# Pairs of heads scored in 64-row tiles over one key row, with the query rotated by token, in the first attention of a two-layer model

**Trace summary.** How to read it: one execution, slowest core, us unless ns; L and a number is a source line. 1 busy time by engine, 2 the same in 40 slices (tenths; PEclk the granted TensorE clock), 3 DMA queues, 4 the chain that set the end, 5 groups by cost and what they waited for, 6 DMA issues and landing times. The chain is left out here.

```text
span 2745.2 us, 52838 instructions
## 1 busy us (share of the span) xinstructions
PE 2229.8 (81%) x14997; PEld 1419.5 (52%) x15077; DVE 2001.7 (73%) x5929; ACT 1302.7 (47%) x2700; POOL 775.9 (28%) x1295
## 2 busy tenths in 40 slices
PE   3899999999999999999744399999999999832591
PEld 2777778778778778777622123322322223231360
DVE  4877777777777777777577598888888888375135
ACT  1555455555545545545412126666666666700350
POOL 3445454454444444444401400000000000002204
PEclk9999999999999999999866569999999999955795
DMA  3000000000000000000101231211212210030112
GB/s 111 7 12 11 9 6 11 11 5 11 11 5 11 11 5 11 11 5 11 34 23 34 60 46 19 33 21 23 31 19 29 26 19 1 3 140 15 43 44 66
DMA packets 96032, 68.79 MB, mean 25 GB/s; under 512 B 50752, under 2 KB 83008, under 8 KB 95296
## 3 DMA queue, kind: packets, MB, share of 16 engines
q1 hardware_dynamic: 88272, 60.82, 10.6%
q0 software_dynamic: 2048, 4.20, 0.5%
q10 hardware_dynamic: 5616, 2.56, 0.3%
HBM read 50.20 MB, written 16.94 MB: 24 GB/s over the span
## 5 line engine op out<-in xcount | busy, mean ns | idle before, releaser
L1461 DVE TENSOR_REDUCE cmax<-ps_q 128x1 f32<-128x512 f32 x1024 | 641.0, 682 | 94.6 <-PE ps_q L1350 92.5
L1315 ACT ACTIVATE pT<-ps_t 128x1024 f32<-128x1024 f32 x512 | 496.3, 1021 | 334.4 <-PE ps_t L1366 329.9
L460 ACT ACTIVATE pr<-ps_s,nmax 128x320 f32<-128x320 f32 x512 | 265.2, 523 | 498.3 <-DVE nmax L742 497.5
L1350 PE MATMUL ps_q<-ka,qa 96*128 96x512 bf16 x1024 | 378.3, 400 | 50.4 <-DMA ka<-parts_dram 31.8
L335 PE MATMUL ps_s<-KT,qT 128*128 (+1 forms) x2048 | 330.6, 290 | 0.0
L335 PEld LDWEIGHTS ps_s<-KT,qT 128*128 128x128 f32 x2048 | 304.7, 205 | 18.6 <-issue 10.6
L1366 PE MATMUL ps_t<-qa,ka 128*128 128x512 bf16 x945 | 288.3, 381 | 9.2 <-DMA qa<-mT 5.4
L1377 PE MATMUL ps_o<-pT,vg 128*32 128x512 f32 x2048 | 272.8, 605 | 0.4 <-ACT pT L1315 0.4
L567 POOL TENSOR_SCALAR pr<-pr,prec 128x320 f32<-128x320 f32 x512 | 270.5, 540 | 0.0
L1350 PEld LDWEIGHTS ps_q<-ka,qa 96*128 96x128 bf16 x1024 | 85.1, 97 | 358.5 <-DVE cmax L1461 267.6
L742 DVE TENSOR_REDUCE nmax<-ps_s 128x2 f32<-128x640 f32 x256 | 208.4, 814 | 66.8 <-PE ps_s L344 66.4
(11 more groups left out here) (248 smaller groups left out, 3470.3 us busy)
## 6 DMA issues: line engine op xcount, KB each, us to landing
qa<-parts_dram SPq DMA_DIRECT2D x144, 64.0 KB
ka<-parts_dram SPq DMA_DIRECT2D x144, 64.0 KB
gV<-gk_dram SPq DMA_DIRECT2D x66, 128.0 KB, 2.9
parts_dram<-part SPq DMA_DIRECT2D x16, 384.0 KB, 2.8
w<-in_w SPq DMA_DIRECT2D x2, 2048.0 KB, 10.3
xg<-xs_dram SPq DMA_DIRECT2D x40, 64.0 KB, 1.8
xs_dram<-zeros SPq DMA_DIRECT2D x39, 64.0 KB, 2.1
ys_dram<-yo ACTq DMA_DIRECT2D x39, 64.0 KB, 1.6
```

The lines of the kernel that those rows point to most:

```text
L460: e = act.activation(pr[:, p % 2, a * KEYS:(a + 1) * KEYS], ps_s[p % 2][:, a, 0:KEYS], ACT.Exp, bias=nmax[:, p % 2, a:a + 1], scale=1.0, a ...
L1315: act.activation(pT[:, step % 2, 2 * k:2 * k + 2, :], ps_t[k][:, :, :], ACT.Exp, scale=SCALE1).then_inc(t_exp, 1)
L1350: pe.matmul(ps_q[bank(s, (kind, c))][:, :], qa[0:FULL, hg, a, k * P:(k + 1) * P], ka[0:FULL, hg, a, h * 512:(h + 1) * 512], start=True, st ...
L1461: dve.tensor_reduce(cmax[:, a, k, h:h + 1], ps_q[bank(s, (kind, c))][:, :], AX.X, ALU.max, negate=True).then_inc(unit_read, 1)
```

**Timings so far.**

- median of 3 runs: 2749.15 us (2748.05 to 2756.35)
- the profiled execution: 2747.04 us, span 2745.2 us
- busy over the span: PE 2229.8 us (81%), DVE 2001.7 us (73%), ACT 1302.7 us (47%), POOL 775.9 us (28%)
- L335, local scores, PE, x2048: 330.6 us busy
- L344, segment scores, PE, x1024: 152.8 us busy
- L358, turning probabilities, PE, x1280: 203.5 us busy
- L331, masks, PE, x512: 161.6 us busy
- L742, maxima, DVE, x256: 208.4 us busy
- L665, centred keys, DVE, x528: 158.5 us busy
- L489, keys copied, ACT, x520: 195.5 us busy

**Task.**

```python
q  = rotary(x @ Wq) * 64 ** -0.5          # 4 x 1024 tokens, 16 heads of 64
kv = rotary(x @ Wkv)
lkv = layernorm(look_around(window(kv)))  # this window of 128 and the one before
pk = softmax(segments(kv) @ Wproj)        # segments of 16 tokens
gkv = layernorm(sum(segments(kv) * pk))   # 64 segment keys per sequence
sim = concat([q @ gkv.T, q @ lkv.T])      # 64 + 256 keys for each query, both masked
out = softmax(sim) @ concat([gkv, lkv]) @ Wout + bout
```

**Change tried.**

- Queries are projected by token (two products 512 wide with the unswapped weights), rotated by VectorE with the same tables as the keys, added by GpSimd, turned by TensorE a pair of heads at a time, and scaled in the copy by ScalarE.
- A pair's queries then fill 128 rows, head a in rows 64a to 64a+63, and its keys too. KT holds, for each pair, one row of segment, local and again segment keys (64 + 256 + 64), so that each head's 320 scores are one product of 64 rows. Pair 0 of a tile stays in two products, since its segment keys arrive late.
- ScalarE copies a turned group of keys with one instruction instead of four, and does one such copy, of keys or queries, in every pass.
- The segment part of the output product is split into two products 64 columns high.
- VectorE centres and scales keys with two instructions over 8 heads at once, instead of eight instructions over one head each.
- The ring of three key tiles becomes two alternating places, with masks to match. The tables wqs and csT are no longer loaded; wq, half of wqs in size, is.

```diff
 GLOB = (2 * P, 0)
 LOCAL = (0, NSEG)
-RING = 3
+KROW = 2 * P + 2 * NSEG
+KLOC = NSEG
+KSEG = (NSEG + 2 * P, 0)
+TURNS = 5
...
     cosn = sb("cosn", [P, WIN, DH])
     sinn = sb("sinn", [P, WIN, DH])
     masks = sb("masks", [P, WIN, 2, KEYS], BF16)
...
     ident = sb("ident", [P, P])
...
-    qT = sb("qT", [P, 2, H0, P])
-    KT = sb("KT", [P, H0, RING * P])
-    KG = sb("KG", [P, H0, NSEG])
...
+    rcq, rsq = sb("rcq", [P, H0, DH]), sb("rsq", [P, H0, DH])
...
+    qr = sb("qr", [P, H0, DH])
+    dif = sb("dif", [P, H0, DH])
...
-        def q(n, np_, quad):
-
-            if quad == 0:
+        def q(n, np_, half):
+            if half == 0:
                 pe.wait_ge(rot_products, 2 * n + 2)
             else:
-                pe.wait_ge(q_done, 4 * n + quad)
-            for k in range(4):
-                mm = pe.matmul(ps_r[:, k * P:(k + 1) * P], wqs[:, 4 * quad + k, :], xT[:, np_, :],
-                               start=True, stop=True)
-            mm.then_inc(q_ready, 1)
+                pe.wait_ge(q_products, 2 * n + 1)
+            pe.matmul(ps_r[:, :], xT[:, np_, :], wq[:, half * 512:half * 512 + 512],
+                      start=True, stop=True).then_inc(q_ready, 1)
...
+            pe.wait_ge(vst_done, 2 * n + j // 2 + 1)
             for k in range(2):
                 h = 4 * j + 2 * k
                 mm = pe.transpose(ps_k[:, k * P:(k + 1) * P], vst[:, h:h + 2, :].rearrange("p h d -> p (h d)"),
                                   ident[:, :])
-            mm.then_inc(keys_ready, 1)
+            mm.then_inc(turn_ready, 1)
+
+        def query_turn(n, j):
+            pe.wait_ge(qr_done, 2 * n + j // 2 + 1)
+            for k in range(2):
+                h = 4 * j + 2 * k
+                mm = pe.transpose(ps_k[:, k * P:(k + 1) * P], qr[:, h:h + 2, :].rearrange("p h d -> p (h d)"),
+                                  ident[:, :])
+            mm.then_inc(turn_ready, 1)
+
+        def side_turn(t, p):
+
+            pe.wait_ge(turn_copied, 8 * t + p + TURNS)
+            if p < 2:
+                keys_turn(t, 2 + p)
+            elif p == 2:
+                query_turn(t, 3)
+            elif p < 6:
+                query_turn(t + 1, p - 3)
+            else:
+                keys_turn(t + 1, p - 6)
...
-        def scores(t, par, p, slots, w):
-            if p % 2 == 0:
-                pe.wait_ge(kt_copied, 16 * t + 4 + 2 * p)
-            pe.wait_ge(q_done, 4 * (t + 1))
+        def scores(t, par, p, w):
+            if p in (0, 4, 6):
+                pe.wait_ge(turn_copied, 8 * t + TURNS + {0: 0, 4: 1, 6: 3}[p])
 
             if p >= 2 or not is_first(t):
                 pe.wait_ge(exp_done, PAIRS * t + p - 1)
             bank = ps_s[p % 2]
             for a in range(2):
-                h = 2 * p + a
                 pe.matmul(bank[:, a, 0:KEYS], identb[:, :], masks[:, bass.ds(w, 1), a, :].rearrange("p a k -> p (a k)"),
                           start=True, stop=False)
-                for k, slot in enumerate(slots):
-                    at = LOCAL[a] + k * P
-                    pe.matmul(bank[:, a, at:at + P], qT[:, par, h, :], KT[:, h, bass.ds(slot * P, P)],
...
-        def seg_scores(t, par, p):
-            bank = ps_s[p % 2]
-            if p == 0:
-                pe.wait_ge(kg_copied, t + 1)
             for a in range(2):
-                h = 2 * p + a
-                mm = pe.matmul(bank[:, a, GLOB[a]:GLOB[a] + NSEG], qT[:, par, h, :], KG[:, h, :], start=False, stop=True)
+                rows = slice(DH * a, DH * a + DH)
+                if p == 0:
+                    pe.matmul(bank[:, a, LOCAL[a]:LOCAL[a] + 2 * P], qT[rows, par, p, :],
+                              KT[rows, p, KLOC:KLOC + 2 * P], start=False, stop=False)
+                else:
+                    at = (KLOC, 0)[a]
+                    mm = pe.matmul(bank[:, a, 0:KEYS], qT[rows, par, p, :], KT[rows, p, at:at + KEYS],
+                                   start=False, stop=True)
+            if p:
+                mm.then_inc(scores_ready, 1)
+
+        def seg_scores(t, par):
+            bank = ps_s[0]
+            pe.wait_ge(kg_copied, t + 1)
+            for a in range(2):
+                rows = slice(DH * a, DH * a + DH)
+                mm = pe.matmul(bank[:, a, GLOB[a]:GLOB[a] + NSEG], qT[rows, par, 0, :],
+                               KT[rows, 0, KSEG[a]:KSEG[a] + NSEG], start=False, stop=True)
             mm.then_inc(scores_ready, 1)
 
-        def turn(t, p, keys=None):
+        def turn(t, p, side):
 
             if p or not is_first(t):
                 pe.wait_ge(p_copied, PAIRS * t + p)
-            if p in (0, 1, 6, 7):
-                pe.wait_ge(kt_copied, 16 * t + {0: 12, 1: 16, 6: 20, 7: 24}[p])
-            if keys is not None:
-                keys_turn(*keys)
...
-            pe.matmul(ps_o[:, at:at + P], gV[:, par, p, :], pT[:, 4 * P:5 * P], start=True, stop=False,
-                      skip_group_check=True)
+            for a in range(2):
+                pe.matmul(ps_o[DH * a:DH * a + DH, at:at + P], gV[:, par, p, a * DH:(a + 1) * DH], pT[:, 4 * P:5 * P],
+                          start=True, stop=False, skip_group_check=True)
             for s in range(2):
                 for a in range(2):
                     h = 2 * p + a
-                    mm = pe.matmul(ps_o[DH * a:DH * a + DH, at:at + P], V[:, (par + 1 + s) % 2, h * DH:(h + 1) * DH],
+                    mm = pe.matmul(ps_o[DH * a:DH * a + DH, at:at + P], V[:, s, h * DH:(h + 1) * DH],
                                    pT[:, (2 * a + s) * P:(2 * a + s + 1) * P], start=False, stop=(s == 1),
                                    skip_group_check=True)
             mm.then_inc(pv_done, 1)
...
-        def copy_keys(n, slot, j):
-
-
-            act.wait_ge(keys_ready, 4 * n + j + 1)
-            for a in range(2):
-                for to in range(2):
-                    act.activation(KT[DH * to:DH * to + DH, 4 * j + a:4 * j + 4:2, bass.ds(slot * P, P)],
-                                   ps_k[DH * a:DH * a + DH, :].rearrange("p (k t) -> p k t", k=2), ACT.Copy
-                                   ).then_inc(kt_copied, 1)
-
-
-        act.wait_ge(zeroed, 6)
+        def copy_turn(t, p, own, other):
+
+            act.wait_ge(turn_ready, 8 * t + p + TURNS + 1)
+            if 2 <= p < 6:
+                dst, scale = (qT[:, own, 6:8, :] if p == 2 else qT[:, other, 2 * p - 6:2 * p - 4, :]), DH ** -0.5
+            elif p < 2:
+                dst, scale = KT[:, 4 + 2 * p:6 + 2 * p, KLOC + own * P:KLOC + own * P + P], 1.0
+            else:
+                dst, scale = KT[:, 2 * p - 12:2 * p - 10, KLOC + other * P:KLOC + other * P + P], 1.0
+            act.activation(dst, ps_k.rearrange("p (k t) -> p k t", k=2), ACT.Copy, scale=scale).then_inc(turn_copied, 1)
...
+        def add_query(n, half):
+            pool.wait_ge(q_products, 2 * n + half + 1)
+            if not is_first(n):
+                pool.wait_ge(turn_ready, 8 * n - 6 if half == 0 else 8 * n)
+            hs = heads(half)
+            pool.tensor_tensor(qr[:, hs, :], rcq[:, hs, :], rsq[:, hs, :], ALU.add).then_inc(qr_done, 1)
...
-        def q_mult(n, np_, w, quad):
-            dve.wait_ge(q_ready, 4 * n + quad + 1)
-            dve.tensor_tensor(qT[:, np_, 4 * quad:4 * quad + 4, :], ps_r[:, :].rearrange("p (h t) -> p h t", h=4),
-                              csT[:, bass.ds(w * P, P)].unsqueeze(1).to_broadcast([P, 4, P]),
-                              ALU.mult).then_inc(q_done, 1)
+        def rotate_query(n, w, half):
+            dve.wait_ge(q_ready, 2 * n + half + 1)
+            if not is_first(n):
+                dve.wait_ge(qr_done, 2 * n)
+            hs = heads(half)
+            r = ps_r[:, :].rearrange("p (h d) -> p h d", h=8)
+            c = cosn[:, bass.ds(w, 1), :].to_broadcast([P, 8, DH])
+            h = DH // 2
+            s0 = sinn[:, bass.ds(w, 1), 0:h].to_broadcast([P, 8, h])
+            s1 = sinn[:, bass.ds(w, 1), h:DH].to_broadcast([P, 8, h])
+            dve.tensor_tensor(rcq[:, hs, :], r, c, ALU.mult)
+            dve.tensor_tensor(rsq[:, hs, 0:h], r[:, :, h:DH], s0, ALU.mult)
+            dve.tensor_tensor(rsq[:, hs, h:DH], r[:, :, 0:h], s1, ALU.mult).then_inc(q_products, 1)
 
         def stats(n, half):
             dve.wait_ge(kvr_done, 2 * n + half + 1)
...
             own.wait(mark)
             if not is_first(n):
                 dve.wait_ge(vn_done, 2 * n)
-            for h in range(8 * half, 8 * half + 8):
-                c = dve.tensor_scalar(cen[:, h, :], kvr[:, h, :], sm[:, 2, h:h + 1], sm[:, 7, h:h + 1],
-                                      ALU.subtract, ALU.mult)
-            c.then_inc(cen_done, 1)
+            hs = heads(half)
+            own.wait(own.done(dve.tensor_tensor(dif[:, hs, :], kvr[:, hs, :],
+                                                sm[:, 2, hs].unsqueeze(2).to_broadcast([P, 8, DH]), ALU.subtract)))
```

(138 more changed lines are left out.)

9 lines of the change are left out of this document (removed).

**Forecast.** TensorE bounds at first, then VectorE and its round through ScalarE at 35 to 36 us a tile: 5 us less times 31.5 tiles, 157 us, plus about 7 from start-up, less some collisions, gives 2598 us, range 2540 to 2675.

**Effect.** Run time went up by 2.6%.

The changed kernel takes 2831.91 us (median of 4, 2805.58 to 2858.69) against 2750.38 us for the kernel before: a ratio of 1.0261, with the 95% interval 1.0172 to 1.035. It is slower, by 1.7 to 3.5%. Its executions spread by 53 us, so differences from it of less than some 25 us say little.

A forecast was written before the change was run, and what follows sets the result against it.

The forecast's parts named there:

- Its likeliest case: First attention: VectorE and its round through ScalarE bound at 35 to 36 us a tile; chance of a faster kernel 0.93.
- TensorE is the bound and is relieved: First attention: TensorE, working 37.4 of a tile's 40.5 us, bounds, and the change cuts it to about 26 us.
- The split segment product: Output product, segment values: splitting it into two saves TensorE 1 us a tile.
- The sum: Per-tile addition of costs: TensorE saves 9.7 us on scores and 1 on segment values; VectorE's passes give 35 to 36.
- The rival named: Half-row products run one after another and late copy plus GpSimd work stretch passes: 41 us a tile, 2770 us; slower 0.05.
- the late copy and GpSimd's extra work: Scores at the tile's edge wait for a last copy of turned keys; GpSimd's added sums help stretch passes beyond TensorE's 32 us.
- The bound passes to VectorE at 35 to 36 us: First attention: with TensorE relieved, VectorE and its round through ScalarE bound, 5 us a tile less, 157 us in all.
- some new collisions: VectorE beside GpSimd's two added sums: a small loss set against the gains, given no size of its own in the prediction.
- Two spread instructions save 2 us a tile: Key centring on VectorE: two instructions of 0.69 us replace eight costing 2.4 us, 2 us less a tile.
- The round of 2.0 us through ScalarE: Each pass: from the start of the maxima to the reciprocals VectorE needs 2.0 us even with little between.

**Why the prediction was wrong.**

The forecast was 2598 us; measured were 2832 us, on the other side of the kernel before, where the forecast had put a chance of 0.05. Its likeliest case ended with 35 to 36 us a tile; the changed kernel takes 42.4.

**Main cause.** TensorE was relieved, but the tile goes by VectorE's round, and the change made that round longer in two places, by 3.2 and 3.1 us a tile. The larger is GpSimd's new sum of the rotated query. With it and with the product for the logits that it pushes back, GpSimd works beside VectorE's variance block, which went from 3.6 to 6.9 us; with the sum cut to one column of 64, the kernel took 2752.7 us and its ratio to the kernel before fell from 1.0261 to 1.0030. The other is the wait of pair 0's scores for the last copy of keys, with the halved clock behind it: with that wait moved to the copy it needs, 2781.9 us, a ratio of 1.0137. With both edits, 2704.4 us, a ratio of 0.9853. Both together took 3.4 us off the 42.4 of a tile and not the whole 6.3: part of the collision stays (the block takes 4.8 us with the sum cut, not 3.6), and at every second tile edge a stop of VectorE lay beneath the wait (below).

**TensorE is the bound and is relieved: right in kind.** Products in 64 rows overlap as was read off those in 64 columns: a pair's scores take 0.81 us at the full clock (110.8 us over 137 pairs, in the changed kernel with TensorE's two long waits filled with added products), forecast 0.7, one after another 1.4. The split segment product saved less than the 1 us named: values and segment values take 1.04 us a pair there and 1.11 before, 0.5 us a tile, and the kernel before ran at a granted clock of 0.92, so part of that is the clock. In all TensorE needs about 29.6 us a tile at the full clock (713.4 less 132.3 us of fill, over 19.6 tiles), not 26. The sum took what the groups of products cost, 9.7 and 1 us, off the engine's busy time of 37.4 us (which gives 26.7); but the groups overlap. In the kernel before they add up to 942 us where the engine is busy for 739, so a group's cost does not come off in full. None of this decided the outcome. The rival named, products in halves of rows running one after another, did not occur; its other half, the late copy and GpSimd's extra work, was what happened. It was priced at 41 us a tile and 2770 us.

**The bound passes to VectorE at 35 to 36 us: the step that failed.** The sum took VectorE's instructions at the length they had before, and put GpSimd's two sums down as "some new collisions"; 2749 less 157 and 7 is 2585 us, so the forecast held 13 us for them. They cost 1.83 and 1.21 us in each tile for instructions of about 0.18, and with the sum cut the kernel was 64 us faster by the ratios to the kernel before. The late copy was inside the 35 to 36 us but not counted by the order of TensorE's queue, where values and the turning of the segment keys stand behind the scores that wait. It is 3.1 us a tile by the timeline, and moving it made the kernel 34 us faster by the ratios.

The Trainium skill, "GPSIMD Engine Reference", Key points, says that GpSimd shares its SBUF interfaces with VectorE and contends with VectorE instructions that have two inputs in SBUF or run in a two-port mode. The trace agrees: the first instruction of the variance block has two such inputs, took 1.83 us, and ended within 0.05 us of GpSimd's product.

**Two spread instructions save 2 us a tile: right, and taken back elsewhere.** They take 0.69 and 0.71 us instead of 2.4. With the edge wait moved, the query sum cut and TensorE's wait for the logits filled, the spread form is worth 3.4 us as it stands (2701.9 against 2705.3) and 56.3 us once 24 tiny writes lengthen the loop (2649.0). The stop also stood beneath the wait at the tile's edge. With that wait moved, the stretch from the segment keys to the maxima, 5.2 us in the changed kernel, took 4.0 us at an edge with the stop (625.94 to 629.89) and 2.7 and 1.6 us at the edges on either side. So moving it gave 34 us, and not the 98 that 3.1 us would be over 31.5 tiles.

The Trainium skill, "Advanced Engine Details and Errata", ISA Cache, has an engine's instructions in two cache lines of 16 KB, 256 instructions each. By that, whether a loop of this size stays in would depend on where it begins and ends. No run here varied the position alone, so this stays an explanation that fits.

**The round of 2.0 us through ScalarE: right.** In pass 3 the reciprocals start 2.0 us after the maxima (625.23 to 627.23), of which VectorE waits 1.20.

**What is left.** With the edge wait moved, the sum cut, the logits wait filled and the loop lengthened, a tile takes 37.4 us, 1.4 to 2.4 above the forecast's 35 to 36, of which the padding is 0.2 (4.2 us busy in 800), and the kernel 2649 us. That kernel computes only part of the query's sum, so it shows what the sum costs there and is no finished version. What makes up the rest was not followed; the first instruction of the variance block still takes 0.79 us there.

**What to carry to other kernels.**

When work is moved to GpSimd, draw what VectorE runs at that moment: here a small instruction with two operands in SBUF, 0.17 us long alone, lasted until GpSimd's large one beside it was done, 1.83 us. When a counting wait is shared by a rotating series of copies, give each consumer the count of the copy it reads, above all at the head of an in-order queue. Look at the instruction queue's packets and at idle time without a releaser whenever a loop's length changes: 24 more instructions made this one some 53 us faster.

**What the runs showed of the hardware that was not expected.**

- VectorE's loop stopped for 3.1 us a turn in the forms with the shorter loop (113 packets on the instruction queue) and not with 24 more instructions (43 packets), whether these are centring or padding.
- A TensorE idle time of 3.1 us at the tile's edge was followed by 6 us of work at 1.2 GHz (607.5 to about 613.5 us). Filling both waits of the tile brought 57 us by the ratios where the chain ran through TensorE behind the wait. Filling the logits wait where VectorE set the pace brought nothing, with the clock up from 0.91 to 0.97.
- A VectorE instruction on 16 columns with a single tensor input took 1.21 us beside GpSimd's sum and 0.175 us with the sum cut: those with two inputs are not the only ones that GpSimd holds.
- What runs after the first attention, the same code in every kernel, took 1381.5 to 1385.6 us in the four kernels with 43 packets on that queue and 1388.2 to 1391.8 us in the six with 113. Why is open.
